# Ternary quantization of the second FFN matrix on GpSimd, later casts on ScalarE, and one semaphore for each quarter of the convolution weights

### Which function is being tuned?

```python
def _bit_quant(w):                                  # both FFN matrices
    scale = jnp.maximum(jnp.mean(jnp.abs(w)), EPS)
    w_ternary = jnp.clip(jnp.round(w / scale), -1.0, 1.0)
    return w + jax.lax.stop_gradient(w_ternary - w)
# FFN: x (1024 tokens, 256), w1 (1024, 256), w2 (256, 1024)
h = gelu(x @ w1q.T + b1)
y = h @ w2q.T + b2
# attention: 32 heads of 64, 1024 tokens
kb = (k + tile(k_pos)).reshape(b, H, nc, CBS, DH)   # nc = 16 blocks of 64 tokens
ck = einsum('bhnti,hoit->bhno', kb, kc_w) + kc_b    # the "convolution"; the same for v
# compressed attention over ck, cv; local attention over windows of 128; gated sum; @ w_out
x = x + attention(xn) + ffn(xn)
```

### Which lines change?

The two ternary instructions on w2 move from VectorE to GpSimd, between the builds of kvb and the additions of b2; a semaphore `scales` tells GpSimd that the scale is there. ScalarE casts the second half of w1 after the GELU of block 1 instead of block 0; the cast of w2 stays behind the GELU of block 3 and waits for GpSimd. Each quarter of the convolution weights has its own semaphore, and TensorE waits for a quarter just before it uses it. The wait ahead of `cast_w1(0)` repeats one that ScalarE has already passed.

```diff
-        conv_in = [sem(f"conv_in{s}") for s in range(2)]
+        conv_in = [[sem(f"conv_in{s}_{m}") for m in range(4)] for s in range(2)]
...
+        scales, w2q_ready = sem("scales"), sem("w2q_ready")
...
-                    sp.dma_start(conv_w[s][:, 16 * m:16 * m + 16], src[:, 16 * m:16 * m + 16]).then_inc(conv_in[s], 16)
+                    sp.dma_start(conv_w[s][:, 16 * m:16 * m + 16], src[:, 16 * m:16 * m + 16]).then_inc(conv_in[s][m], 16)
...
                     build(kv, half)
+            pool.wait_ge(scales, 1)
+            link(pool.tensor_scalar(w2_s, w2_s, wstat[:, 9:10], 1.0, ALU.mult, ALU.min))
+            pool.tensor_scalar(w2_s, w2_s, -1.0, ROUND, ALU.max, ALU.add).then_inc(w2q_ready, 1)
             pool.wait_ge(small_in, 48)
...
-            def conv(slot, t0, t1):
+            def conv(slot, use, t0, t1):
 
                 for t in range(t0, t1):
+                    if t == t0 or t % 16 == 0:
+                        pe.wait_ge(conv_in[slot][t // 16], (use + 1) * 16)
...
-                            pe.wait_ge(conv_in[0], 64)
...
-                    pe.wait_ge(conv_in[nx], (pr.nxt_use + 1) * 64)
                     pe.wait_ge(csim_read, p + 1)
-                    conv(nx, 0, 16)
+                    conv(nx, pr.nxt_use, 0, 16)
...
-            def cast(n, w_T, w_s):
+            def cast_w1(n):
+                c = slice(512 * n, 512 * n + 512)
                 act.wait_ge(wq_ready, n + 1)
-                act.activation(w_T, w_s, ACT.Copy, bias=-ROUND).then_inc(wt_ready, 1)
-
-            def cast_w1(n):
-                cast(n, w1_T[:, :, 512 * n:512 * n + 512], w1_s[:, :, 512 * n:512 * n + 512])
-
+                act.activation(w1_T[:, :, c], w1_s[:, :, c], ACT.Copy, bias=-ROUND).then_inc(wt_ready, 1)
+
+            act.wait_ge(xnt_done, 4)
             cast_w1(0)
...
-                    if n == 0:
+                    if n == 1:
                         cast_w1(1)
                     if n == 3:
-                        cast(2, w2_T[:], w2_s)
+                        act.wait_ge(w2q_ready, 1)
+                        act.activation(w2_T[:], w2_s, ACT.Copy, bias=-ROUND).then_inc(wt_ready, 1)
...
+            dve.sem_inc(scales, 1)
...
-            ternary(0, w1_s[:, :, 512:1024])
+            ternary(w1_s[:, :, 512:1024])
...
-                    if n_h == 1:
-                        ternary(1, w2_s)
```

More of the change, by code:

```diff
@@ L556, in _ @@
                             pe.wait_ge(bd_ready, 8)
-                            pe.wait_ge(conv_in[0], 64)
                         m = ft // 2
-                        last = conv(0, 16 * m, 16 * m + 16)
+                        last = conv(0, 0, 16 * m, 16 * m + 16)
                         if m == 3:
@@ L687, in pair @@
                 if prep:
-                    conv(nx, 16, 32)
+                    conv(nx, pr.nxt_use, 16, 32)
                 pv(1)
@@ L692, in pair @@
                 if prep:
-                    conv(nx, 32, 48)
+                    conv(nx, pr.nxt_use, 32, 48)
                 comp_out(0)
@@ L703, in pair @@
                 if prep:
-                    conv(nx, 48, CBS).then_inc(conv_done, 1)
+                    conv(nx, pr.nxt_use, 48, CBS).then_inc(conv_done, 1)
                 y(2)
@@ L1014, in _, with ternary @@
             link(dve.reciprocal(wstat[:, 8:10], wstat[:, 2:4]))
-            def ternary(n_w, w_s):
-                link(dve.tensor_scalar(w_s, w_s, wstat[:, 8 + n_w:9 + n_w], 1.0, ALU.mult, ALU.min))
+            dve.sem_inc(scales, 1)
+            def ternary(w_s):
+                link(dve.tensor_scalar(w_s, w_s, wstat[:, 8:9], 1.0, ALU.mult, ALU.min))
                 dve.tensor_scalar(w_s, w_s, -1.0, ROUND, ALU.max, ALU.add).then_inc(wq_ready, 1)
-            ternary(0, w1_s[:, :, 0:512])
+            ternary(w1_s[:, :, 0:512])
             for half in range(2):
```

### Where does the old version spend its time?

The page is one execution under the profiler, slowest core; times in us unless marked ns, Lnnn a source line. Parts: engine busy times, 40 slices in busy tenths (PEclk is TensorE's granted clock), DMA queues, the critical chain, the costliest instruction groups (busy, mean ns, idle before and its releaser), DMA issues.

```text
span 541.3 us, 21371 instructions
## 1 busy us (share of the span) xinstructions
PE 520.1 (96%) x9002; PEld 406.7 (75%) x9002; DVE 394.8 (73%) x1237; ACT 294.3 (54%) x848; POOL 183.2 (34%) x240
## 2 busy tenths in 40 slices
PE   6998998999999999999999999999999999999965
PEld 6876786778787778777777878777877777777844
DVE  6597767695958687776869595868777686859574
ACT  3867537374654736372737465463637282746451
POOL 4898014133241515142313324151514142322231
PEclk9997999999999999999999999999999999999999
DMA  8910734080807162452618080716244351700002
GB/s 286 387 52 2 311 137 205 27 329 2 346 10 311 45 242 113 145 211 94 262 27 330 3 352 3 314 42 252 103 183 173 109 246 56 299 4 11 2 2 79
DMA packets 18287, 82.65 MB, mean 153 GB/s; under 512 B 3728, under 2 KB 7056, under 8 KB 9744
## 3 DMA queue, kind: packets, MB, share of 16 engines
q1 hardware_dynamic: 18192, 81.29, 38.3%
HBM read 80.24 MB, written 1.05 MB: 150 GB/s over the span
## 4 chain that ended last, share of the span: by engine, by line
PE 88%; DVE 8%; issue 2%; ACT 1%; DMA 1%; POOL 0%; DVEq 0%; POOLq 0%
PE bank L455 25%; PE bank L473 12%; PE bank L609 11%; PE bank L639 11%; PE bank L494 7%; PE bank L599 6%; PE bank L575 3%; PE bank L629 3%; DVE turned_o L1127 2%; PE bank L464 2%; PE bank L660 2%; PE bank L621 2%; PE bank L666 1%; PE bank L528 1%; PE bank L546 1%
## 5 line engine op out<-in xcount | busy, mean ns | idle before, releaser
L408 POOL TENSOR_TENSOR prob_pad<-prob_pad,rloc 128x384 f32<-128x384 f32 (+1 forms) x128 | 99.8, 801 | 294.4 <-DVE rloc L1116 293.2
L827 ACT ACTIVATE prob_pad<-s_neg,ncol 128x192 f32<-128x192 f32 (+1 forms) x256 | 112.1, 440 | 47.4 <-DVE ncol L1045 46.0
L1045 DVE CUSTOM_DVE_ANT_0 s_neg<-bank,mask_l 128x192 f32<-128x192 f32 (+1 forms) x256 | 74.4, 346 | 19.8 <-PE bank L494 18.1
L987 DVE TENSOR_TENSOR kvb<-bank,pos_T 64x512 f32<-64x512 f32 x120 | 82.4, 687 | 2.8
L455 PE MATMUL bank<-xr_h,pw_h 128*128 128x512 f32 x192 | 79.7, 415 | 0.4 <-POOL pw_l L326 0.4
L1122 DVE TENSOR_TENSOR acc<-acc,bank 128x512 f32<-128x512 f32 x64 | 44.0, 688 | 49.3 <-PE bank L639 49.3
L455 PE MATMUL bank<-xr_l,pw_h 128*128 128x512 f32 x192 | 75.3, 392 | 0.0
L455 PE MATMUL bank<-xr_h,pw_l 128*128 128x512 f32 x192 | 74.8, 390 | 0.0
L473 PEld LDWEIGHTS bank<-conv_w,kvb 128*32 128x32 f32 x4096 | 61.3, 111 | 16.8 <-issue 15.8
L473 PE MATMUL bank<-conv_w,kvb 128*32 128x64 f32 x4096 | 72.0, 222 | 1.7 <-issue 1.6
L843 ACT COPY turned_o<-bank 128x512 f32<-128x512 f32 (+1 forms) x112 | 57.6, 560 | 17.6 <-PE bank L609 12.3
(11 more groups left out here) (159 smaller groups left out, 850.7 us busy)
## 6 DMA issues: line engine op xcount, KB each, us to landing
conv_w<-in_conv_dram SPq DMA_DIRECT2D x64, 1024.0 KB, 9.2
proj_w<-in_proj_dram SPq DMA_DIRECT2D x16, 384.0 KB, 3.3
raw<-in_w_dram SPq DMA_DIRECT2D x2, 1024.0 KB, 7.9
out_w<-in_L_attn_w_out_dram SPq DMA_DIRECT2D x16, 128.0 KB, 2.1
acc<-in_x_dram SPq DMA_DIRECT2D x4, 256.0 KB, 3.5
out_dram<-acc SPq DMA_DIRECT2D x4, 256.0 KB, 2.2
pos_T<-in_pos_dram SPq DMA_DIRECT2D x1, 960.0 KB, 20.0
conv_b<-in_bias_dram SPq DMA_DIRECT2D x16, 16.0 KB, 12.1
```

What stands on the lines that cost most here:

```text
L408: pool.tensor_tensor(out=prob[:, b % 4, :, lo:KW], in0=prob[:, b % 4, :, lo:KW], in1=rloc[:, b].unsqueeze(2).broadcast_to([P, 2, KW - lo]) ...
L827: act.activation(prob[:, b % 4, h, lo:KW], s_neg[:, b % 2, h, lo:KW], ACT.Exp, bias=ncol[:, b, h:h + 1], scale=-1.0, accum_out=lsum[:, b, ...
L987: dve.tensor_tensor(out=kvb[r, :, c:c + NB // 2], in0=ps[r, :].rearrange("p (n t) -> p t n", t=CBS), in1=pos, op=ALU.add).then_inc(bd2_rea ...
L1045: ins = dve.tensor_tensor_reduce(out=s_neg[:, b % 2, h, lo:KW], in0=p_sim[h][:, (b % 2) * 256 + lo:(b % 2) * 256 + KW], in1=mask_l[:, 1 if ...
```

### What were the times without the change?

| what | value |
|---|---|
| median of 3 executions | 546.61 us (545.1 to 546.67) |
| the profiled execution | 543.04 us, its span 541.3 us |
| TensorE busy | 520.1 us, 96% |
| VectorE busy | 394.8 us, 73% |
| ScalarE busy | 294.3 us, 54% |
| GpSimd busy | 183.2 us, 34% |
| granted TensorE clock, mean | 0.994 of full speed |
| 4 DMAs of convolution weights per pair | 1024 KB each, median 9.2 us to landing |

### Faster or slower?

Change in run time: +1.1%.

The changed kernel takes 551.98 us (median of 4, 550.93 to 553.17) where the kernel before takes 545.88 us on the same chip (median of 4, 545.1 to 546.67). The ratio is 1.0112, 95% interval 1.0082 to 1.0143: slower by about 6.1 us, where 542.1 us had been forecast.

What follows compares the result with a forecast made beforehand. Up to 76 us it took handovers between engines to bind the kernel, behind that a TensorE busy almost throughout. Sum: 546.6 - 3.2 (first layer) - 1.3 (convolution) = 542.1 us, range 538.8 to 546.2.

Steps and rivals of the forecast that it cites:

- The duration of a GpSimd step: GpSimd's two ternary steps on w2: 3.7 us each at its cast's 1.8 ns an element, 7.3 us for both.
- the 2 us that it allowed for the hold: First-layer blocks: 2 us of the 5.2 us to be won expected to be given back, leaving 3.2 us.
- The strongest way to the other side: GpSimd steps of about 6 us hold VectorE twice, w2 comes after 42 us: about 549 us; slower had 0.09.
- The hold on VectorE: Long GpSimd instructions can hold VectorE's ternary steps on the first matrix, and the fifth block, for 1 to 3.5 us.
- the 5.2 us that the prediction saw in the first layer: Last first-layer blocks: 2.67 us wait ahead of the seventh plus 2.5 us from the low clock, about 5.2 us.
- not 3.2 us: Gain at the start after the 2 us given back: 3.2 us, expected to reach the end nearly whole.
- A gain of 1.3 us: First pair's convolution: its 1.39 us wait for all four weight quarters mostly goes, saving about 1.3 us.

### Why was the prediction wrong?

The change put the two ternary instructions on the second FFN matrix on GpSimd, let TensorE wait for each quarter of the convolution weights by itself, and was forecast to take 542.1 us; it took 551.98 us against 545.88 us.

**The main cause.** The two GpSimd instructions take 14.6 us where 7.3 us had been reckoned, and while they run VectorE's ternary steps on the first matrix (w1) are held, one behind each of them. With the two instructions back on VectorE and all else of the change kept, the kernel took 543.09 us where the kernel before took 544.76 us. With three GpSimd instructions of the same kinds on scratch data added to that, 16.2 us in its trace and waited for by nobody, it took 555.37 us. So occupying GpSimd there costs 12.3 us by itself, with no data handed over; the price is higher than the change's own, as VectorE had its steps on the second matrix (w2) to do as well. In the changed kernel VectorE's two steps on the second half of w1 last 5.33 and 7.45 us (0.75 and 0.85 us where nothing held them), the cast of this half is at 45.35 us and not at 34.83 us as before, and TensorE stands idle for 9.10 us ahead of the fifth first-layer block and then runs at half the clock to 50 us. In the kernel before it had stood idle for 2.67 us, ahead of the seventh.

**The duration of a GpSimd step.** The prediction took 3.7 us from the rate of GpSimd's cast, 1.8 ns an element. Measured: 7.17 and 7.40 us, 3.5 to 3.6 ns an element, twice that, and more than the 2.9 ns of its two-input additions. This was the mis-sized term, and the 2 us that it allowed for the hold went wrong with it. With GpSimd's steps on half of w2 only (the other half is left without them), 4.0 us each, the kernel took 544.53 us against 544.63 us: no loss. The strongest way to the other side named in the prediction, steps of 6 us that hold VectorE twice, a delivery after 42 us and 549 us in the end, was what happened, with a still longer step; its chance had been put at 0.09, although a rate for an instruction of two arithmetic operations stood in no row.

**The hold on VectorE.** The prediction saw that a GpSimd instruction can hold a VectorE step and gave 1 to 3.5 us for it. That a hold would come was right; its size was not. In the changed kernel and in the one with scratch data, each of the four VectorE steps ended 0.54 to 0.55 us behind the GpSimd instruction of 2048 or 1536 elements that it met. The Trainium skill, page "SBUF — State Buffer", section "Who interferes with whom", says that VectorE and GpSimd share a port pair, which VectorE takes in its 2-port modes (a `tensor_scalar` can enter them), and that whoever issues first keeps the pair for the whole instruction. By that rule a VectorE step started at 32.5 us would end behind GpSimd's end at 37.29 us; the trace agrees with 37.83 us. The same page has a VectorE instruction with two inputs in SBUF contend with GpSimd's reads. Here the measurements are less strict than the rule in three places. With VectorE's w1 steps put ahead of GpSimd's, a subtraction with two inputs in SBUF was stretched from 0.69 to 4.86 us, but ended at 44.2 us inside a GpSimd step that ran to 46.29 us. With GpSimd's steps on half of w2, 1024 elements each, VectorE's first w1 step ran in 0.75 us in the midst of GpSimd's 4.01 us, and only the second was held, for 0.6 us. With the steps cut into pieces of 256 elements VectorE's steps took 0.75 and 0.85 us, while the GpSimd piece beside them took 1.76 us instead of 1.14. Why the shorter GpSimd instructions hold less was not found.

**What else moved.** The prediction looked at the first-layer blocks alone and let the second layer follow. It left out that the bias additions, queued on GpSimd behind the new steps, move into VectorE's splits of the GELU results. With GpSimd's steps on half of w2 all first-layer waits were gone, and the second layer could start at 44.32 us instead of 50.11: the 5.2 us that the prediction saw in the first layer are there, and a little more. But the second layer then waited 3.2 us for the splits, and behind the wait the granted clock was 0.71 from 50 to 55 us. It took 13.2 us where it had taken 8.1 us, so it ended 0.75 us earlier than before, not 3.2 us. This step failed independently of the first. In the changed kernel the second layer starts 4.8 us late and takes 10.8 us where it took 8.1 us, so that 2.7 us of the 7.45 us by which the first pair starts later arise there.

**Lateness.** Cutting the steps into pieces freed VectorE but made w2 ready only at 51.2 us, TensorE waited 12.1 us, and the kernel took 552.37 us against 544.76 us. With VectorE's w1 steps put ahead of GpSimd's, ScalarE waited 6.40 us for w2, and the first pair started only 1.7 us earlier than in the changed kernel. So there were two ways to lose, and in the changed kernel both fell due within a microsecond (w2 at 44.78 us, w1 at 45.32 us). No run separates the two at the changed kernel's own lengths; both hang on GpSimd's 14.6 us.

**The convolution's semaphores.** A gain of 1.3 us was forecast at the convolution of the first pair. The wait stands inside the first pair, at the convolution that prepares the second. Alone on the kernel before the semaphores brought 542.38 us against 544.76 us, and in the trace the time from the first pair's start to the second's fell from 30.60 to 29.17 us, 1.4 us. This step held, and it is why the changed kernel is 7.45 us behind at the first pair's start and 6.02 us at the second's.

**Open.** The kernel with GpSimd's steps on half of w2 starts its second pair 2.2 us earlier than the kernel before, while the medians differ by 0.1 us and the interval allows 1.3 us; where the rest goes wasn't found. Its values in half of w2 differ from the real ones, and the last pair ran at 0.89 of the clock for 15 us in its profile.

### What carries over to other kernels?

Before work is moved to GpSimd, time that very instruction there at its size, with both of its operations; the step needed twice the time that a cast's rate had promised. Then treat its whole duration as time that VectorE may lose, above all in long instructions (here 1536 elements and more): a long GpSimd instruction beside short VectorE ones on a critical handover can cost more than the moved work did (here 14.6 us against 4.0 us), and whatever is queued behind it on GpSimd moves into a new neighbourhood as well. One semaphore for each piece of a large load is a cheap gain where the first use waits for the last piece.

### What did the runs show that was not expected?

- A GpSimd instruction with two arithmetic operations on a 128x2048 float32 tile took 7.2 to 7.4 us (3.5 to 3.6 ns an element; 3.9 ns at 128x1024, where VectorE ran beside it), while VectorE needed 2.03 and 1.92 us for the same two on the same tile. The Trainium skill, page "GPSIMD Engine Reference", section "3.1 Elementwise — side-by-side cycle accounting", gives about 1.8 cycles of 1.2 GHz an element as the best case of a tight loop. An estimate from that page's figure is 3.1 us for 2048 elements; the measured step is at least 2.3 times as long, and the measurement decides.
- Eight GpSimd instructions of 256 elements took 9.11 us while VectorE was idle, where one of 2048 took 7.40 us: cutting it cost about 0.2 us a piece. The eight that ran beside VectorE's work took 11.20 us.
- GpSimd instructions of 1024 elements did not hold VectorE throughout. With GpSimd's steps on half of w2, a VectorE `tensor_scalar` (0.75 us) and a cast (0.42 us) ran at free speed in their midst. Beside the scratch instruction of 1024 elements VectorE's first step on w2 took 1.28 us, and that GpSimd instruction took 5.04 us where the steps on half of w2 took 4.0 us.
- The granted clock at TensorE's return after the idle time of 9.10 us was 0.50, the 1.2 GHz level, from 45 to 50 us, and 0.92 in the five microseconds after. After an idle time of 2.67 us in the kernel before it was 0.50 over the same stretch.
